# Edge stage of a graph attention kernel: another event releases the second four gathers of a group

**Profiler page.** How to read it: one execution, slowest core, us unless ns; L and a number is a source line. 1 busy time by engine, 2 the same in 40 slices (tenths; PEclk the granted TensorE clock), 3 DMA queues, 4 the chain that set the end, 5 groups by cost and what they waited for, 6 DMA issues and landing times.

```text
span 2566.0 us, 42823 instructions
## 1 busy us (share of the span) xinstructions
PE 1783.6 (70%) x12098; PEld 1559.1 (61%) x12098; DVE 1767.6 (69%) x5422; ACT 1552.0 (60%) x3225; POOL 1178.2 (46%) x1167
## 2 busy tenths in 40 slices
PE   6405555555545655555654679999939999999998
PEld 5304434434434434443443468888839999999998
DVE  7218788888888888888888978777645555555554
ACT  3336656655655655655665457776736767676674
POOL 2365666666666666666666013333422222222222
PEclk9757677767767767767767789999969999999999
DMA  7745665566566566566566322222173535534532
GB/s 228 200 132 157 180 187 167 177 188 172 172 186 178 170 186 174 162 196 177 161 181 167 135 62 73 94 87 74 66 234 46 116 44 141 150 52 111 115 49 37
DMA packets 276607, 358.07 MB, mean 140 GB/s; under 512 B 118918, under 2 KB 208863, under 8 KB 271635
## 3 DMA queue, kind: packets, MB, share of 16 engines
q1 hardware_dynamic: 211954, 202.64, 25.4%
q0 software_dynamic: 63840, 151.61, 24.8%
q10 hardware_dynamic: 576, 1.09, 0.1%
HBM read 464.93 MB, written 95.79 MB: 219 GB/s over the span
## 4 chain that ended last, share of the span: by engine, by line
PE 38%; DVE 31%; issue 14%; another core or an unknown queue 8%; ACT 3%; DVEq 3%; DMA 1%; POOL 1%; SPq 0%; ACTq 0%; POOLq 0%
PE bank L1147 11%; PE bank L1149 11%; PE bank L1148 11%; DVE edge_mem L1018 5%; DVE win_mem L1044 4%; PE bank L950 3%; DVE win_mem L982 2%; DVEq L979 2%; DVE win_mem L1040 2%; DVE old L979 2%; DVE piece_lo L1143 1%; DVE seg_max L1055 1%; DVE edge_sum L1063 1%; DVE seg_max L1057 1%
## 5 line engine op out<-in xcount | busy, mean ns | idle before, releaser
L764 POOL DMA_INDIRECT edge_mem<-node_table,src_col x880 | 835.0, 949 | 495.0 <-issue 219.0
L950 PE MATMUL bank<-edge_mem 128*128 128x264 f32 x1760 | 529.5, 461 | 11.6 <-DVE edge_mem L1018 4.4
L1147 PE MATMUL bank<-expert_rounded 128*128 128x256 f32 x1792 | 508.6, 284 | 28.0 <-DVE expert_rounded L1143 27.8
L1148 PE MATMUL bank<-expert_rounded 128*128 128x256 f32 x1792 | 508.3, 284 | 0.0
L1149 PE MATMUL bank<-expert_rounded 128*128 128x256 f32 x1792 | 508.3, 284 | 0.0
L950 PEld LDWEIGHTS bank<-edge_mem 128*128 128x128 f32 x1760 | 381.6, 226 | 120.1 <-issue 42.2
L1882 POOL DMA_INDIRECT out<-expert_mem,slot_tok x112 | 174.1, 1554 | 499.6 <-DVE expert_mem L1819 479.6
L1147 PEld LDWEIGHTS bank<-expert_rounded 128*128 128x128 f32 x1792 | 345.3, 193 | 28.4 <-issue 26.0
L1148 PEld LDWEIGHTS bank<-expert_rounded 128*128 128x128 f32 x1792 | 345.3, 193 | 0.0
L1149 PEld LDWEIGHTS bank<-expert_rounded 128*128 128x128 f32 x1792 | 345.3, 193 | 0.0
L1143 DVE TENSOR_TENSOR expert_rounded<-expert_mem,expert_rounded 128x512 fp32r<-128x512 f32 x280 | 194.0, 693 | 214.9 <-ACT expert_rounded L1869 134.0
(11 more groups left out here) (236 smaller groups left out, 3788.2 us busy)
## 6 DMA issues: line engine op xcount, KB each, us to landing
expert_rounded<-split_w SPq DMA_DIRECT2D x228, 1024.0 KB
edge_mem<-step_place SPq DMA_DIRECT2D x55, 512.0 KB
split_w<-piece_hi SPq DMA_DIRECT2D x72, 256.0 KB
split_w<-piece_lo SPq DMA_DIRECT2D x72, 256.0 KB
piece_full<-in_L_ffn_W SPq DMA_DIRECT2D x64, 256.0 KB
expert_mem<-expert_rows SPq DMA_DIRECT2D x224, 64.0 KB, 2.7
edge_mem<-node_table,src_col POOLq DMA_INDIRECT x880
node_table<-win_mem SPq DMA_DIRECT2D x12, 544.0 KB
```

What stands on the lines that cost most here:

```text
L764: pool.indirect_dma_start(gath[g % NGB][:, t, :], None, node_table, bass.IndirectOffsetOnAxis(ap=src_col[:, k, t % 2:t % 2 + 1], axis=0)). ...
L950: ins = pe.matmul(bank[4 + at % 3][:, 0:AGG], onehot[g % 2][:, 2 * k + j, :], gath[g % NGB][:, 2 * k + j, 0:AGG], start=(j == 0), stop=(j ...
L1147: pe.matmul(out_ap, s_hi, m_lo, start=start, stop=False)
L1148: pe.matmul(out_ap, s_lo, m_hi, start=False, stop=False)
```

**Starting point.**

| what | value |
|---|---|
| time, median of 3 | 2568.27 us (2565.95 to 2571.64) |
| the profiled execution, its span | 2567.2 us, 2566.0 us |
| busy in the span: PE, DVE, ACT, POOL | 70%, 69%, 60%, 46% |
| gathers (line 764): number, mean | 880, 949 ns |
| two gathers in a row: start to start | 1.25 us |
| line 1063 reads the edge values: two groups in a row | 833.52 and 857.21 us |
| wait of line 1063 for them, 300 to 1380 us | 144.8 us in 45 waits |
| granted TensorE clock, 780 to 1020 us | 0.71 of full speed |

**Computes.**

```python
h = (xn @ W).reshape(N, HEADS, HEAD_DIM)
a_src = jnp.einsum('nhd,hd->nh', h, att_src)
a_dst = jnp.einsum('nhd,hd->nh', h, att_dst)
e = jax.nn.leaky_relu(a_src[src] + a_dst[dst], NEG_SLOPE)
emax = jax.ops.segment_max(e, dst, num_segments=N)
ee = jnp.exp(e - emax[dst])
denom = jax.ops.segment_sum(ee, dst, num_segments=N)
alpha = ee / denom[dst]
msg = h[src] * alpha[:, :, None]
agg = jax.ops.segment_sum(msg, dst, num_segments=N)
```

**Modification.** One wait of GpSimd. The second four gathers of group g waited until the logits of group g - 2 were turned (line 913); now they wait until the edge values of group g - 3 are formed (line 921). In TensorE's order both lie in the same iteration: line 913, then line 921, then line 927, whose event still releases the third four. No other instruction changes.

```diff
                 for t in range(GT):
                     if g >= NGB and t % QUART == 0:
                         if t == QUART:
-                            pool.wait_ge(asrc_turned, g - 1)
+                            pool.wait_ge(edge_vals, g - 2)
                         if t == 2 * QUART:
                             pool.wait_ge(cand_turned, g - 1)
                         if t == 3 * QUART:
```

**Effect.** The kernel now needs 8.3% more time.

The changed kernel takes 2780.12 us (median of 8 runs) against 2567.03 us before: ratio 1.0825, interval 1.0811 to 1.0838, 213 us slower. The forecast had the direction, not the size. The profiled execution took 2782.51 us, its span is 2781.2 us.

The account below looks back on a forecast made before the run. Bound by a loop through VectorE and TensorE of 23.7 us a group; 5.1 us added at line 939 less 2.7 saved at line 921 gives 2.4 us, 122 us over 51 groups: 2690 us, range 2635 to 2735.

Parts of the forecast that it names:

- the two terms of the sum: Per group: edge products (line 921) freed, 2.7 us less; products of the maxima (line 939) held, 5.1 us more.
- move with them: Sums on TensorE, after the maxima of line 939: they shift with the 5.1 us, with no term of their own.
- one of the short bf16 products: Edge stage: GpSimd's gathers set how fast TensorE's short bf16 products come out, as at lines 921 and 939.
- The rate behind the hold: Line 939 beside gathers: 16 products take 16 gathers' time, 19.9 us in the ungated start.
- The forecast's other side, about 2430 us,: Line 939 not held by gathers, only line 921's 2.7 us saved, 138 us over 51 groups; faster given 0.15.

**Why the prediction missed: the sums grew, they did not only move.**

**The main cause.** The change makes GpSimd issue longer runs of gathers without a pause, and beside such runs TensorE's results reach their readers late (they are held). A group of 2,048 edges has 16 gathers. Before, they came as two runs of four and one of eight (41 and 21 runs between 500 and 1000 us), and the run of eight ended at the products that form the edge values (line 921). The change lays a run of eight or twelve over the products that form the maxima (line 939), and mostly a second run of eight over the sums of the weighted messages (line 950): 26 runs of eight, 4 of twelve and only 8 of four. In each of the 17 groups between 500 and 1000 us VectorE then waits for the maxima, and 13 times gets them only when the run has ended. That placing, and not the new wait, is the loss: with the new wait kept, and the third four gathers held until the maxima and the last four until half of the sums, so that the run of eight again ends at line 921, the kernel takes 2602.07 us against 2597.86 us before, ratio 1.0015, where the change alone has 1.0825.

**The direction was right, and the two terms of the sum were of the right kind, but together they give little.** The forecast said that the edge products would be freed (2.7 us a group) and that the products of the maxima would be held (5.1 us). Measured in the stretches of a group: the edge values are had 3.3 us sooner (5.39 to 2.07 us after the node values, line 1011), the maxima 4.1 us later (6.16 to 10.29 us after the edge values are read, line 1063). Both were mis-sized to the side of too slow, by 0.6 and 1.0 us. As measured they leave 0.8 us a group, 42 us over the 51 groups that have these waits, and not the 2.4 us and 122 us forecast: that the forecast came as near as it did is partly luck.

**The step that failed is that the sums "move with them".** They were taken to keep their length, without a reason. From the reading of the maxima to the end of the node values (lines 969 to 1011) a group takes 15.72 us in place of 12.33 us, 3.4 us more, and no term stood for that. 4.14 + 3.39 - 3.32 is 4.21 us a group, 215 us over the 51 groups; measured were 213 us.

**Why the step failed.** The prediction read the hold as one of the short bf16 products. The fp32 sums are held too. When the third four gathers of the changed kernel wait for the maxima, so that eight gathers run beside the sums, the maxima come as early as before, yet the sums take 19.3 us and the ratio is 1.0652. And when the last four of the changed kernel wait for half of the sums, the sums are back at 12.9 us and the ratio falls to 1.0421. In the kernel before, the four gathers beside the first sums did them no visible harm: VectorE's waits where it reads the sums (line 1044) come to 1.5 us in all between 300 and 1380 us, after the change to 54.8 us.

**The rate behind the hold isn't borne out either.** The prediction read 16 products in the time of 16 gathers from the start of the stage, where the gathers run without a pause (19.9 us), and let line 939 pass one product for each gather. But with the last four gathers behind half of the sums, its 16 products were read 4.8 us after they were sent (median of 19 groups), 15 times while the run of eight still went on. And in that start ScalarE is late too: its activations at line 858 begin 1.4 us apart (from 152.61 to 156.81 us), against 0.3 us beside the run of eight after the change (16 in 4.78 us from 835.04 us). So the 19.9 us may have another cause, which stays open, and that the hold still came out within 1.0 us is partly luck.

**TensorE's clock is lower in the sums, but no run shows that this costs time.** Windows of 2 us, kernel before and then after; columns are the stretch, its length, busy time (and count) of PE, PEld, DVE, ACT and POOL, then the granted clock, DMA share and GB/s:

```profile
843.00:845.00 2.00, 2.00 (x9) 1.47 (x10) 1.98 (x9) 2.00 (x2) 1.10 (x2) 1.00 0.35 104
845.00:847.00 2.00, 2.00 (x11) 1.61 (x9) 1.97 (x10) 2.00 (x2) 0.94 (x1) 1.00 0.25 70
847.00:849.00 2.00, 2.00 (x9) 1.36 (x8) 1.80 (x9) 2.00 (x2) 1.66 (x2) 1.00 0.37 98
```

```profile
842.00:844.00 2.00, 0.00 (x0) 0.00 (x0) 1.10 (x4) 2.00 (x2) 1.53 (x2) 1.00 0.40 98
844.00:846.00 2.00, 1.10 (x4) 0.68 (x4) 1.57 (x6) 2.00 (x3) 1.30 (x2) 0.94 0.37 111
846.00:848.00 2.00, 0.37 (x2) 0.25 (x2) 0.80 (x3) 1.21 (x3) 0.44 (x1) 0.50 0.24 70
848.00:850.00 2.00, 2.00 (x5) 1.59 (x6) 2.00 (x10) 0.00 (x0) 1.45 (x2) 0.50 0.66 170
850.00:852.00 2.00, 2.00 (x6) 1.49 (x6) 1.80 (x9) 0.00 (x0) 1.64 (x2) 0.50 0.93 212
```

In these windows before, TensorE is busy at the full clock of 2.4 GHz. After, it sends nothing from 842 to 844 us, is hardly busy from 846 to 848, and the granted clock falls to 0.50, the level of 1.2 GHz, on which the next sums run. In the mean over the sums' stretch the granted clock is 0.90 before and 0.81 after, over whole groups 0.71 and 0.72. But in the kernel before without its wait for the maxima, 9 of the 17 groups between 500 and 1000 us have only 0.72 to 0.77 in that stretch, and their sums take 12.1 us, no longer than before. And the hold doesn't need the lower clock: when the third four gathers waited for the maxima, the fourth sum was held at a granted clock of 1.00 (800 to 804 us). Whether the clock has a part in the 3.4 us was not separated.

**Not the data of the gathers.** With rows of 32 bytes in place of 1,088 the gathers' queue moves 1.18 MB in place of 39.30 MB between 500 and 1000 us, and the change still costs nearly as much: the changed kernel took 2806.58 us against 2603.14 us, ratio 1.078, both with narrow rows. The Trainium skill, in "SBUF — State Buffer", section "SBUF: two separate sides", says that engine ports and DMA ports of that memory can't contend; these runs agree, at 1.0825 with wide rows and 1.078 with narrow ones. The Trainium skill, in "DMA: Bandwidth & Descriptors", section "SWDGE vs HWDGE vs iDMA", has GpSimd compute a pair of descriptors for each DMA operation. The narrow gathers keep the number of rows, and GpSimd's part didn't shrink: in the changed kernel a gather took 946 ns in the mean in place of 948 ns. What of the issuing holds TensorE's results, the descriptors or the instruction as such, no run here shows. The Trainium skill, in "SBUF — State Buffer", section "SBUF: two separate sides", also says that TensorE waits for nobody on the engine side of the memory; the runs show its results held while GpSimd issues, and whether that happens at the memory stays open.

**Not the reader.** In the kernel before, ScalarE waits for the candidates that TensorE turns (line 927, sent at 830.32 us) and VectorE for the edge values; both are released within 0.04 us of each other, at 833.56 and 833.52 us, and GpSimd, which waits for the candidates too, at 833.80 us. ScalarE's row:

```profile
833.56 0.29 ACT L878 CAST cand<-bank 128x128 bf16<-128x128 f32 x1 [7.60 <-remote]
```

After the change VectorE reads the edge values at 830.51 us, in the middle of a gather (830.10 to 831.04 us), without a wait. So it isn't a reading engine that the gathers hold.

**Not late gathers.** No wait for a gather's data stands among the waits after the change, and when the gathers are issued earlier (the wait for the maxima taken out of the kernel before) the kernel is slower, 2734.54 against 2593.57 us.

**The forecast's other side, about 2430 us,** rested on the products of the maxima (line 939) not being held by gathers. They are held: VectorE waits for them 4.0 us a group after the change (157.9 us in 39 waits between 300 and 1380 us), and before the change not at all.

**What to carry to other kernels.**

A stream of indirect gathers has to be placed by what TensorE does beside each run, not only by when the buffers come free: a group took 23.9 or 28.1 us here with the same 16 gathers, by where they pause. Before a wait that paces them is moved, lay out every run between two pauses and ask which products of TensorE are sent well inside it. Products sent in the second gather of a run of twelve were read after 1.5 to 2.1 us, without a wait (10 groups of the kernel before without its wait for the maxima); products sent in the third gather of a run of eight were read after 4.0 to 7.1 us (19 groups of the changed kernel with its last four gathers behind half of the sums). A pause that is given to one product must not come out of the next one's. A loop that has groups without the suspected load (here the last ones, 19.8 us) bounds the size of the whole effect from one trace, if one also asks what else these groups lack.

**What had not been expected of the hardware.**

The loss hardly depends on the bytes: with 1,088 or 32 a row the change has ratios of 1.0825 and 1.078. The hold isn't confined to small bf16 products: with the third four gathers of the changed kernel held until the maxima, an fp32 sum, sent from 798.30 us on, was read 5.0 us after the one ahead of it (799.29 to 804.27), when the two before were 1.5 and 1.7 us apart, and 1.1 us after the end of the run.

TensorE's rows don't show the hold: line 939 stands in the trace with 0.59 us for its 16 products when they are read 2.1 us after sending, and with 0.58 us when they are read after 6.2 us. Nor do the rows tell whether the products or only the signals of their end are late: after the change the first sums' products (line 950) stand at 835.03 us, right behind line 939 and 5.7 us before the maxima are read. The Trainium skill says in "Perfetto Trace Analysis", section "Summary: the profiler window per engine type", that TensorE's window runs from the prefetch to an estimated end; the trace agrees, with 0.59 and 0.58 us in the two cases. Only the wait of the reader, ended by "remote" (a release whose origin the trace doesn't show), tells of the hold.
